# Swapping the last two side tasks of each batch in a software-pipelined attention core

## The diff under test

In the table of side tasks "out" moves from the eighth step of a batch to the seventh, and "neg" from the seventh to the eighth, on all engines. "neg" of a batch is then in the step directly ahead of the first one that uses it. The pipeline's last step, now empty, is dropped.

```diff
-    LAST = STEPS + 8
+    LAST = STEPS + 7
...
         r, i = divmod(p, H // 2)
-        kind, b = (("project", r + 3), ("value", r + 1), ("turn 0", r - 1), ("turn 1", r - 1), (None, 0), ("back", r - 1),
-                   ("neg", r + 1), ("out", r - 1))[i]
+        kind, b = (("project", r + 3), ("value", r + 1), ("turn 0", r - 1), ("turn 1", r - 1), (None, 0), ("back", r - 1), ("out", r - 1),
+                   ("neg", r + 1))[i]
```

## The computation

```python
q = (query @ Wq.T + bq).reshape(b, tq, NUM_HEADS, HEAD_DIM).transpose(0, 2, 1, 3)
k = (key @ Wk.T + bk).reshape(b, tk, NUM_HEADS, HEAD_DIM).transpose(0, 2, 1, 3)
v = (value @ Wv.T + bv).reshape(b, tk, NUM_HEADS, HEAD_DIM).transpose(0, 2, 1, 3)
scores = jnp.einsum('bhqd,bhkd->bhqk', q, k) / np.sqrt(HEAD_DIM)
attn = jax.nn.softmax(scores, axis=-1)
out = jnp.einsum('bhqk,bhkd->bhqd', attn, v)
out = out.transpose(0, 2, 1, 3).reshape(b, tq, EMBED_DIM)
return out @ Wo.T + bo
```

## Where the time went without the edit

| | |
|---|---|
| median of 3 runs | 2351.2 us (2346.9 to 2351.82) |
| profiled execution: time, span | 2351.82 us, 2349.7 us |
| TensorE matmul, VectorE, ScalarE, GpSimd busy | 82%, 69%, 56%, 25% |
| chain that ended last | PE 45%, DVE 32%, issue 9%, ACT 6% |
| 390 to 532 us, most of the first attention that uses `Narrow`: TensorE busy | 128.45 of 142 us, granted clock 0.92 |
| TensorE matmuls idle until a row maximum (L1226) is done, three attentions | 19.6 us, 75 times |

### One profiled run, no edit

One profiled execution on the slowest core, in us unless ns is written; L12 is line 12 of the kernel. 1 busy time (PEld: TensorE's weight loads), 2 busy tenths in 40 slices (PEclk: granted clock), 3 DMA queues, 4 the chain that ended last, 5 costly groups with the idle time before them and its releaser, 6 DMA issues.

```text
span 2349.7 us, 38487 instructions
## 1 busy us (share of the span) xinstructions
PE 1929.0 (82%) x13680; PEld 1305.0 (56%) x13680; DVE 1611.6 (69%) x3738; ACT 1312.8 (56%) x2684; POOL 597.8 (25%) x567
## 2 busy tenths in 40 slices
PE   6999775997999999975987177889998899759896
PEld 4666563445777777752444054556555577524465
DVE  6777775866666666636857965888888646658653
ACT  4666542775777777723765435666666421327732
POOL 2112002203322333215102542333333100132025
PEclk9999995998999999986988588999999899859988
DMA  4000003411000000005401000000000100064122
GB/s 187 1 1 1 1 1 108 128 54 36 1 1 1 1 1 1 1 1 153 135 1 74 0 1 1 1 1 1 1 1 1 43 12 1 1 211 135 34 65 86
DMA packets 80013, 87.43 MB, mean 37 GB/s; under 512 B 6562, under 2 KB 70099, under 8 KB 78801
## 3 DMA queue, kind: packets, MB, share of 16 engines
q1 hardware_dynamic: 78481, 82.49, 11.2%
q0 software_dynamic: 1344, 2.49, 0.4%
HBM read 54.39 MB, written 30.70 MB: 36 GB/s over the span
## 4 chain that ended last, share of the span: by engine, by line
PE 45%; DVE 32%; issue 9%; ACT 6%; POOL 4%; DMA 2%; SPq 0%; DVEq 0%; POOLq 0%; ACTq 0%
PE bank L469 39%; DVE scratch L1226 4%; DVE scratch L3087 2%; DVE scratch L3107 2%; DVE w_keep L1927 2%; PE bank L653 1%; POOL w_early L3283 1%; PE bank L368 1%; POOL w_early L3278 1%; DVE stats L245 1%; PE bank L693 1%; DVE scratch L721 1%; DVE w_early L2539 1%; PE bank L1195 1%; ACT L2054 1%
## 5 line engine op out<-in xcount | busy, mean ns | idle before, releaser
L469 PE MATMUL bank<-scratch 64*128 64x256 bf16 (+7 forms) x3056 | 339.9, 306 | 76.2 <-DMA scratch<-parts 39.9
L1226 DVE TENSOR_REDUCE scratch<-bank 128x2 f32<-128x512 f32 x384 | 244.5, 686 | 85.1 <-PE bank L469 82.5
L469 PEld LDWEIGHTS bank<-scratch 64*128 64x128 bf16 (+4 forms) x3056 | 181.2, 122 | 204.0 <-DVE scratch L1226 73.5
L469 PE MATMUL bank<-w_keep,scratch 128*128 128x128 f32 (+4 forms) x1760 | 248.6, 334 | 36.1 <-ACT scratch L806 20.8
L469 PE MATMUL bank<-XNT,w_keep 128*128 128x256 f32 (+4 forms) x800 | 236.9, 435 | 6.7 <-POOL w_keep L2175 4.5
L1312 ACT ACTIVATE w_keep<-bank 128x512 f32<-128x512 f32 x384 | 212.5, 597 | 52.4 <-PE bank L469 44.6
L469 PEld LDWEIGHTS bank<-w_keep,scratch 128*128 128x128 f32 (+3 forms) x1760 | 185.6, 186 | 97.2 <-issue 47.8
L469 PE MATMUL bank<-w_early,scratch 64*128 64x256 f32 (+3 forms) x1152 | 164.5, 349 | 40.3 <-ACT w_early L3192 25.9
L469 PEld LDWEIGHTS bank<-XNT,w_keep 128*128 128x128 f32 x800 | 149.6, 197 | 58.9 <-issue 29.5
L469 PEld LDWEIGHTS bank<-w_early,scratch 64*128 64x128 f32 (+3 forms) x1152 | 119.2, 184 | 85.0 <-ACT w_early L3192 30.0
L806 ACT ACTIVATE scratch<-bank,scratch 128x256 f32<-128x256 f32 x256 | 100.5, 475 | 77.4 <-DVE scratch L721 77.4
(11 more groups left out here) (457 smaller groups left out, 4065.9 us busy)
## 6 DMA issues: line engine op xcount, KB each, us to landing
scratch<-parts SPq DMA_DIRECT2D x24, 1024.0 KB, 4.9
parts<-scratch SPq DMA_DIRECT2D x192, 96.0 KB, 2.5
parts<-scratch SPq DMA_DIRECT2D x96, 64.0 KB, 2.1
w_early<-pack_l3f SPq DMA_DIRECT2D x1, 5206.0 KB, 15.6
w_keep<-pack_l2f SPq DMA_DIRECT2D x1, 2124.0 KB, 12.7
w_early<-pack_mamba SPq DMA_DIRECT2D x1, 2120.0 KB, 19.0
w_keep<-pack_l2x SPq DMA_DIRECT2D x1, 2049.0 KB, 8.0
w_keep<-taps SPq DMA_DIRECT2D x4, 512.0 KB, 5.4
```

The lines of the kernel that those rows point to most:

```text
L469: return pe.matmul(out, lhsT, rhs, start=start, stop=stop, skip_group_check=True)
L1226: dve.tensor_reduce(neg[:, :, h], self.k.bank[5 - g % 2][:, :].rearrange("p (t s) -> p t s", s=S), AXX, ALU.max, negate=True).then_inc(*s. ...
```

## Timing with the edit

The kernel now needs 0.72% more time.

The changed kernel takes 2367.2 us (median of 4 runs, 2365.7 to 2369.0), the kernel before 2351.5 us: a ratio of 1.0072, 95% interval 1.0054 to 1.0089, or 16 us more. The prediction was 2369 us.

A forecast was written before the change was run, and what follows sets the result against it. TensorE was taken to set the pace in the three attentions, waiting for VectorE's row maxima. 21 boundaries times 0.9 us gave 19 us, and 2351 + 19 = 2370 us; the prediction was 2369 us, range 2361 to 2376.

The forecast's parts named there:

- the slack of the copy is used up: At the batch boundary: the copy into negt, before 1.2 us ahead of its user, now ends at 1125.5, after both exponentials.
- The pair of exponentials: ScalarE in the batch's eighth step: starts 0.64 us after the SEL matmuls and takes 1.17 us, about 1124.0 to 1125.1.
- the last step begins later by the difference of the two side tasks: Eighth step of a batch: begins 0.43 us later, as output matmuls (0.71 us) replace transposes (0.28) in the seventh.
- 0.9 us for each batch: Next batch's first SEL matmuls: start at about 1125.6 instead of 1124.70, for seven batches in each of three attentions.
- the first batch costs some tenths: First batch of each attention: its copy follows steps without exponentials, so it adds at most some tenths, three times.
- the forecast of 19 and some tenths: Three attentions: 21 times 0.9 = 19 us, plus at most some tenths for each of three first batches.
- VectorE's shift "is covered by the wait for negt": VectorE's add and statistics come one step earlier, right behind the cutting of the maxima; the wait for negt covers it.
- the 0.71 us of output matmuls: Seventh step: it ends with these instead of the 0.28 us transposes; matmuls stay the same, only their order moves.
- The way to a faster kernel: Row maxima after the boundary come sooner; a quarter of 19.6 us of waits goes: 2346 us; chance of faster 0.03.

## Looking back

### Why the prediction was right, and which steps of it missed

**The main cause.** Each batch's first matmuls read a small copy (`negt`) that ScalarE makes. The change puts the transposes that feed this copy into the last step of the batch before, and the output product into the step ahead of that. ScalarE takes its work in order, so the copy stands behind the last step's two exponentials: TensorE's matmuls waited for it 22.5 us at 24 places (the weight loads ahead of them 26.9), where before only weight loads had waited, 0.6 us at 3 places. The steady batch takes 0.73 us more. With the copy done twice the changed kernel took 8.6 us more again, TensorE's waits growing by 6.6 us, while the kernel before, with the same doubling, stayed where it was (ratio 1.0006, 0.9995 to 1.0016). The copy sets the pace of the changed kernel, but the slowdown isn't its wait alone: VectorE's row maxima stand right behind it as a second limit, as told below. By the Trainium skill, page "PSUM — Partial Sum Buffer", section "Engine vs sequencer instructions", the queue of ScalarE is strictly first in, first out; the trace agrees: the transposes were done at 1128.61 us and the copy still started at 1129.18, when the exponentials ahead of it ran out.

**Right: the slack of the copy is used up.** The prediction put the 1.2 us that the copy had to spare against a new last step and had TensorE resume 2.2 us behind that step's first matmuls; it resumed after 2.06 us. The pair of exponentials was taken at 1.17 us, as the old step showed it; that row held a short wait of 0.08 us for the second pair of scores, and undisturbed the pair takes 1.09 us. (By these terms the exponentials would end at 1125.2 and the copy at 1125.6, where the prediction wrote 1125.1 and 1125.5; the resumption at 1125.6 stands.) The copy also starts 0.1 us before the pair is listed as ended. The Trainium skill, page "ScalarE: Activation LUTs", section "What ACT_TABLE_LOAD costs", says that ACTIVATEs back to back overlap by about 93 ns; the trace agrees in kind: two exponentials of 0.60 us take 1.08 to 1.09 us, an overlap of about 0.1 us, and two copies of 0.39 us start 0.26 us apart, an overlap of 0.13 us.

**Right: the last step begins later by the difference of the two side tasks.** The output matmuls (0.71 us) stand ahead of it in place of the transposes (0.28 us): forecast 0.43 us, measured 0.43.

**Too large: 0.9 us for each batch.** In the steady middle it was 0.73 us. From the first to the last exponential of an attention the three grew by 5.4, 5.4 and 6.0 us, 16.8 us in all, or 0.80 for each of 21 boundaries, where 19 was forecast. The term that was too large is the time from the last step's first matmuls to the new batch's: 2.06 us and not 2.2, as the pair of exponentials took 1.09 us and the copy started 0.1 us ahead of its end.

**Missed: the first batch costs some tenths.** From the first row maximum to the first exponential the three attentions took 17.4, 14.9 and 17.4 us before, and 18.4, 15.9 and 18.4 after: 1.0 us each, 2.9 together. With the copy done twice they took 0.3 us more again. The first batch waits for the copy like the others; that no exponential stands ahead of it does not help, since the copy was asked for one whole step later.

These two misses nearly cancel: 16.8 and 2.9 are 19.7 us, beside the forecast of 19 and some tenths. From first row maximum to last add the attentions grew by 6.3, 5.9 and 8.6 us in these two traces, 20.8 in all. The whole kernel grew by 16. In the traces the untouched parts between the attentions were 3.2 and 3.6 us shorter after the change; they scatter from 546.5 to 551.1 and from 868.0 to 871.6 us over nine traces with no order by kernel that I can see, so this part is left open. That the kernel came within 2 us of the forecast is in part luck.

**Missed in its reason: VectorE's shift "is covered by the wait for negt".** For the changed kernel it is true, but barely: the row maxima were a second limit, 0.1 us a batch behind the copy. When ScalarE did the copy between its exponentials, TensorE's wait fell from 1.01 to 0.52 us and the kernel still took 2366.3 us, as the scores then waited for row maxima that came late behind the add and the statistics. With the statistics moved back alone it took 2365.7 us; with both 2358.8 us. And with the copy in time, where no wait for it can cover the shift, and the output product early (one step earlier still, in the step in which the maxima are cut), it took 2364.5 us.

**Missed: what a moved task costs depends on the step.** The prediction treated the 0.71 us of output matmuls as time that moves from step to step unchanged. In the old last step they and their add lengthened a batch by only 0.17 us, since TensorE would have waited there for VectorE anyway; when they were put into the fifth step of the next batch, with the transposes in the last step as in the changed kernel, the output product cost 0.91 us a batch (0.27 us of it a wait for row maxima), and that kernel took 2380.2 us, 13 us more than the sum with a fixed cost gave. The old order was good twice over: the copy had a full step, and the long matmuls stood where TensorE had to wait.

**The way to a faster kernel** (an earlier add frees later row maxima) did not occur: TensorE's waits for row maxima were 19.6 us before and 20.0 us after.

### What to carry to other kernels

In a pipeline of in-order engines, measure for each small helper copy the time between its end and its user, and what stands ahead of it in its own engine's queue: here a task moved one step later cost what the work queued ahead of it took beyond the slack, not its own duration. Before easing the wait that ends last, look for the one right behind it; here two waits lay within 0.1 us of each other, and only easing both gave 8 us. In this kernel the long task of the engine that sets the pace was cheapest in the step where that engine would otherwise have waited.

### What the runs showed of the hardware

Two 256-column bf16 copies out of PSUM, listed with 0.39 us each, started 0.26 us apart on ScalarE and delayed their user by 0.27 us. The distances from batch to batch in the steady middle were the same to 0.01 us in the traces of the changed kernel and of the one with the statistics later, 16.21 us in the first attention of both, though their spans were 2375.4 and 2362.4 us. Of that difference some 12 us lay behind the last attention, in a stretch of 565 matmuls where the granted clock was 0.84 in the longer trace, and 0.88 in that of the kernel before.
